# Node features as two fp16 parts in place of three bf16 parts, in the sums over sources of a graph network

**Profile.** The page is one execution under the profiler, slowest core; times in us unless marked ns, Lnnn a source line. Parts: engine busy times, 40 slices in busy tenths (PEclk is TensorE's granted clock), DMA queues, the critical chain, the costliest instruction groups (busy, mean ns, idle before and its releaser), DMA issues. The chain is left out here.

```text
span 7948.8 us, 124234 instructions
## 1 busy us (share of the span) xinstructions
PE 4702.6 (59%) x28437; PEld 3515.5 (44%) x28438; DVE 4461.4 (56%) x14642; ACT 1261.5 (16%) x4005; POOL 4309.1 (54%) x3463
## 2 busy tenths in 40 slices
PE   6589888888888888860038665532222222209696
PEld 5344455555555555540038555432222222208585
DVE  7878666666666666659532667754444444431313
ACT  0023333333333333330000000000000000000101
POOL 0046667666666667660220678777777777740000
PEclk5578867777776777665569555555555555559898
DMA  0001221211221221136527333332222222219191
GB/s 20 1 11 35 59 38 39 59 38 39 57 40 38 39 58 39 37 74 236 162 112 301 70 81 79 83 73 61 61 61 61 57 62 62 57 22 364 43 372 41
DMA packets 612266, 644.26 MB, mean 81 GB/s; under 512 B 396280, under 2 KB 549008, under 8 KB 576519
## 3 DMA queue, kind: packets, MB, share of 16 engines
q1 hardware_dynamic: 471760, 500.71, 20.1%
q0 software_dynamic: 134272, 89.36, 7.5%
q10 hardware_dynamic: 6118, 53.08, 2.0%
HBM read 425.43 MB, written 213.96 MB: 80 GB/s over the span
## 5 line engine op out<-in xcount | busy, mean ns | idle before, releaser
L374 POOL DMA_INDIRECT sorted_rows<-rows,place_i x1600 | 2093.9, 1309 | 1180.0 <-issue 608.7
L1294 POOL DMA_INDIRECT gathered_rows<-feature_table,gather_index x1600 | 2008.1, 1255 | 518.1 <-issue 473.6
L1372 PE MATMUL block_total<-attr_half,block_hot 125*128 125x65 f32 x4192 | 955.9, 421 | 1554.3 <-DMA attr_half<-in_edge_attr_dram 1544.5
L1372 PEld LDWEIGHTS block_total<-attr_half,block_hot 125*128 125x128 f32 x4192 | 912.7, 331 | 1598.4 <-issue 1391.9
L538 PE MATMUL part<-high,low 125*128 x3612 | 1405.3, 528 | 109.6 <-DVE high L414 103.3
L414 DVE TENSOR_TENSOR high<-iota_g,window_keys 125x1568 f16 x903 | 875.2, 969 | 7.4
L1330 DVE TENSOR_SCALAR block_hot<-iota_f,block_keys 125x128 f32<-125x128 f32 x2096 | 604.3, 352 | 425.2 <-PE block_total L1372 264.8
L526 PE MATMUL count_rows<-counts,lo_rows_f 128*125 128x49 f32 x3200 | 761.4, 328 | 0.0
L538 PEld LDWEIGHTS part<-high,low 125*128 x3612 | 436.8, 121 | 683.6 <-issue 613.6
L395 DVE CUSTOM_DVE_ANT_0 picked<-count_rows,oh_hi 125x49 bf16<-125x49 f32 x1600 | 314.0, 235 | 740.8 <-PE count_rows L527 647.7
L526 PEld LDWEIGHTS count_rows<-counts,lo_rows_f 128*125 128x125 f32 x3200 | 673.5, 260 | 92.4 <-issue 87.3
(11 more groups left out here) (343 smaller groups left out, 5496.3 us busy)
## 6 DMA issues: line engine op xcount, KB each, us to landing
piece_round<-slabs SPq DMA_DIRECT2D x140, 1120.0 KB, 7.2
slabs<-slab SPq DMA_DIRECT2D x20, 3920.0 KB, 19.7
piece_conv<-slabs SPq DMA_DIRECT2D x70, 1120.0 KB, 5.2
attr_half<-in_edge_attr_dram SPq DMA_DIRECT2D x262, 250.0 KB
scanned<-scan_out ACTq DMA_DIRECT2D x10, 4480.0 KB
scanned<-message_sums SPq DMA_DIRECT2D x50, 896.0 KB
sorted_rows<-rows,place_i POOLq DMA_INDIRECT x1600
gathered_rows<-feature_table,gather_index POOLq DMA_INDIRECT x1600
```

Source lines behind the costliest of these rows:

```text
L374: pool.indirect_dma_start(sorted_rows[:, :], bass.IndirectOffsetOnAxis(ap=place_i[:, h, u:u + 1], axis=0), rows[:, h, u, :], None).then_in ...
L1294: pool.indirect_dma_start(got[b][:, j, :], None, table[:, :], bass.IndirectOffsetOnAxis(ap=index[b][:, j:j + 1], axis=0)).then_inc(gathere ...
L1372: nc.tensor.matmul(total[b][:, :], hot[:, j, :], attr[j // HALF][:, j % HALF, :], start=False, stop=True, skip_group_check=True).then_inc( ...
```

**Timings so far.**

| what | value |
|---|---|
| median of three runs | 7940.66 us (7926.72 to 7977.16) |
| span of the profiled execution, first to last instruction | 7948.8 us |
| busy share of the span | PE 59%, PEld 44%, DVE 56%, ACT 16%, POOL 54% |
| matmuls of the sums over sources | 2450 in the convolution, 4900 in the gated rounds, of 28437 |
| moved by DMA over the whole span | 644.26 MB, mean 81 GB/s |
| highest rates in the 40 equal slices of the span | 364 and 372 GB/s, in the slices with most of the gated rounds' sums |

**Computes.**

```python
# layer L1, convolution: h scaled by the sender's degree, summed at the receiver (self loops added)
xn = h * rsqrt(max(deg_s, 1))[:, None]
summed = segment_sum(xn[s], r)
...
# layer L3, gated, two rounds t
msg_in = concatenate([hv[dst], hv[src], he], axis=1)
e_act = msg_in @ w_msg[t].T + b_msg[t]
a = segment_sum(e_act, dst)
hv = gru_cell(a, hv, w_ih[t], w_hh[t], b_ih[t], b_hh[t])
```

**Modification.** The features enter the sums as two fp16 parts: the rounded value, and the rest times 4096, rounded. `parts` is fp16, with 2 x 64 + 1 = 129 columns. `split_two` has a memset and three passes in place of a memset and five. After a sum, DVE multiplies the second part by 1/4096 and adds the first in one instruction; the wait between two of DVE's instructions goes with the instruction that it waited for. The table of counts stays in bf16. The order of loops, the buffers, the transfers and the queues are as before.

```diff
@@ -44,6 +44,7 @@
 TLAST = NT - (TB - 1) * P
 KB = -(-NWIN // P)
 HUGE = 3.0e38
+REST_SCALE = 4096.0
 KEY_SCALE = 1.0 / 8
 RANGES = "the ranges are worked out within the tiles"
 
@@ -836,14 +837,14 @@
     return [x & ((1 << 20) - 1) for x in v[0::2]], v[1::2]
 
 
-def split_three(step, nc, out, rest, x):
-
-    step(nc.vector.memset(out[:, :, 3 * D:3 * D + 1], 1.0))
+def split_two(step, nc, out, rest, x):
+
+
+
+    step(nc.vector.memset(out[:, :, 2 * D:2 * D + 1], 1.0))
     step(nc.vector.tensor_copy(out[:, :, 0:D], x))
     step(nc.vector.tensor_tensor(rest, x, out[:, :, 0:D], ALU.subtract))
-    step(nc.vector.tensor_copy(out[:, :, D:2 * D], rest))
-    step(nc.vector.tensor_tensor(rest, rest, out[:, :, D:2 * D], ALU.subtract))
-    step(nc.vector.tensor_copy(out[:, :, 2 * D:3 * D], rest))
+    step(nc.vector.tensor_scalar(out[:, :, D:2 * D], rest, REST_SCALE, None, ALU.mult))
 
 
 def sum_over_sources(nc, turn, slabs, parts, sums):
@@ -853,17 +854,15 @@
     PIECES = HI // PH
     BLOCKS = SPAN // P
     TURNS = NPAD // SPAN
-    PART = 3 * D + 1
+    PART = 2 * D + 1
     with Scope(nc, turn) as s:
         piece = [s.sb(f"piece{k}", [P, PH, SPAN], BF16) for k in range(PIECES)]
-        three = s.sb("three_parts", [P, 2, PART], F32)
-        partial = s.sb("partial_sum", [P, 2, D], F32)
+        halves = s.sb("two_halves", [P, 2, PART], F32)
         bank = [s.ps(f"sum_bank{b}", [P, PART]) for b in range(BLOCKS)]
         piece_in = [s.sem(f"piece_in{k}") for k in range(PIECES)]
         piece_used = s.sem("piece_used")
         block_ready = s.sem("block_ready")
         copied = s.sem("copied")
-        partial_ready = s.sem("partial_ready")
         added = s.sem("added")
         block = s.block()
 
@@ -905,21 +904,19 @@
                     n = i * (2 * BLOCKS) + c
                     act.wait_ge(block_ready, n + 1)
                     act.wait_ge(added, n + 1)
-                    nc.scalar.copy(three[:, c % 2, :], bank[c % BLOCKS][:, :]).then_inc(copied, 1)
+                    nc.scalar.copy(halves[:, c % 2, :], bank[c % BLOCKS][:, :]).then_inc(copied, 1)
 
         @block.vector
         def _(dve):
             with dve.Fori(0, TURNS // 2) as i:
                 for c in range(2 * BLOCKS):
                     n = i * (2 * BLOCKS) + c
-                    t = three[:, c % 2, :]
+                    t = halves[:, c % 2, :]
                     out = sums[:, bass.ds(n * (D + 1), D + 1)]
                     dve.wait_ge(copied, n + BLOCKS + 1)
-                    nc.vector.tensor_tensor(partial[:, c % 2, :], t[:, D:2 * D], t[:, 2 * D:3 * D], ALU.add
-                                            ).then_inc(partial_ready, 1)
-                    nc.vector.tensor_copy(out[:, D:D + 1], t[:, 3 * D:PART])
-                    dve.wait_ge(partial_ready, n + 1)
-                    nc.vector.tensor_tensor(out[:, 0:D], partial[:, c % 2, :], t[:, 0:D], ALU.add).then_inc(added, 1)
+                    nc.vector.tensor_copy(out[:, D:D + 1], t[:, 2 * D:PART])
+                    nc.vector.scalar_tensor_tensor(out[:, 0:D], t[:, D:2 * D], 1.0 / REST_SCALE, t[:, 0:D], ALU.mult,
+                                                   ALU.add).then_inc(added, 1)
 
 
 def wide(x, width=D):
@@ -1122,9 +1119,9 @@
             if by_degree is not None:
                 step(nc.vector.reciprocal(by_degree[:, :], by_degree[:, :]))
                 step(nc.vector.tensor_tensor(scaled[:, :, :], h[:, :, :], wide(by_degree[:, :]), ALU.mult))
-                split_three(step, nc, parts, tmp[:, :, :], scaled[:, :, :])
+                split_two(step, nc, parts, tmp[:, :, :], scaled[:, :, :])
             elif parts is not None:
-                split_three(step, nc, parts, tmp[:, :, :], h[:, :, :])
+                split_two(step, nc, parts, tmp[:, :, :], h[:, :, :])
 
         @block.scalar
         def _(act):
@@ -1139,7 +1136,7 @@
     CH = -(-HI // 4)
     with Scope(nc) as keep:
         h = keep.sb("conv_h", [P, HI, D], F32)
-        parts = keep.sb("conv_parts", [P, HI, 3 * D + 1], BF16)
+        parts = keep.sb("conv_parts", [P, HI, 2 * D + 1], FP16)
         rs = keep.sb("conv_rs", [P, HI], F32)
         sums = keep.sb("conv_sums", [P, NB * (D + 1)], F32)
         normalise(nc, g, "_conv", h, parts, rs)
@@ -1458,7 +1455,7 @@
 
         @block.vector
         def _(dve):
-            split_three(Serial(dve, dve_step), nc, parts, rest[:, :, :], h[:, :, :])
+            split_two(Serial(dve, dve_step), nc, parts, rest[:, :, :], h[:, :, :])
 
 
 def turn_weights(nc, g, w_msg, b_msg, w_ih, w_hh, b_ih, b_hh, weights):
@@ -1715,7 +1712,7 @@
 
     with Scope(nc) as keep:
         h = keep.sb("gated_h", [P, HI, D], F32)
-        parts = keep.sb("gated_parts", [P, HI, 3 * D + 1], BF16)
+        parts = keep.sb("gated_parts", [P, HI, 2 * D + 1], FP16)
         weights = [(keep.sb(f"w_ds{t}", [P, P], F32), keep.sb(f"we{t}", [D + 1, P], F32),
                     keep.sb(f"w_in{t}", [P, 3 * D], F32), keep.sb(f"w_hid{t}", [D + 1, 4 * D], F32))
                    for t in range(2)]
```

**Predicted.** PE was taken to bound the three sums, with the DMA next. Sums 95.3 us shorter plus splits 20.7 us shorter make 116 us, off the median of 7940.66: 7825 us, range 7800 to 7890.

**After the run.** Run time went down by 1.2%.

| | us |
|---|---|
| kernel before, median of 4 runs | 7941.34 (7926.72 to 7977.16) |
| changed kernel, median of 4 runs | 7866.44 (7810.44 to 7878.21) |
| ratio | 0.9882, 95% interval 0.9851 to 0.9912 |
| profiled execution of the changed kernel | 7856.13, span 7854.4 |

The changed kernel is 1.2% faster.

The account below looks back on a forecast made before the run.

Parts of the forecast that it names:

- The forecast's main step: In the three sums over sources: PE becomes faster than the transfers, DMA binds at 426 GB/s, 18.8 us a turn; chance 0.75.
- the DMA doesn't hold 426 GB/s: Rival in the sums: the rate stays near 368 GB/s, the sums as long as before, 7920 us; chance 0.08.
- PE's pace: Matmuls in the sums: 61.5 ns each at 129 columns, down from 86.0 at 193, so 15.8 us a turn on PE.
- the rival of the weight loads: Rival in the sums: weight loads set PE's pace, fewer columns don't help, 7920 us; chance 0.10, 0.05 of it partial.
- The point at which PE would bind: In the sums: PE binds instead of the DMA only if a matmul takes more than 73.7 ns.
- The sum's length: Each sum, first transfer to last DVE step: 6.9 + 183.1 + 0.8 + 2.2 + 0.75 = 193.7 us, 31.8 less than 225.5.
- fp16 at the price of bf16: Moving operand in the sums: fp16 costs nothing over bf16; the rival, half rate, about 8048 us or above, chance 0.03.
- The evacuation at nothing: Copying out each block's sums on ACT and DVE: cost and gain nothing, except the last block's step.
- Three passes of 3.42 us: Feature split on DVE: three passes for five save 6.9 us, three times, 20.7 us; the multiply could take 2.06.
- the rival on the slower side: Rival in the sums: PE's pauses lower the clock to 0.50, the kernel gets slower, 8048 us; chance 0.04.
- SP's waits on PE gone or short: Sign in the sums: SP's waits for PE to give pieces back, 54 and 138.6 us before, vanish or shrink.
- near 9 us or above throughout: Sign in the sums: landing times of pieces stay near 9 us or above; before, 9.4 early and 5.1 later.

Follow-up runs that it names:

- the swap: The changed kernel with its two parts in bf16 in place of fp16, columns and passes the same: 7842.81 us, ratio 0.9876 to the kernel before.
- the repeat: The changed kernel measured once more with no edit, median of 6 runs: 7836.19 us, ratio 0.9864 to the kernel before.

**Why the prediction was right.**

**The bound.** The forecast's main step held: PE goes under the pace of the transfers, and the DMA becomes the bound at the rate of its early rows. The turn was put at 18.8 us; it is 18.97. Seven pieces, 8.03 MB, in 18.97 us are 423 GB/s, held until the last microseconds of the sum. With that the rival "the DMA doesn't hold 426 GB/s" falls: the sag to 349 in the earlier trace rows was PE's, as the run of before without transfers shows too. What holds the rate at 423 GB/s, the queue, the DMA engines or the memory, no run here tells. The Trainium skill's figure of about 358 GB/s for a core's share of HBM (DMA: Bandwidth & Descriptors, section Specifications) is no bound on these transfers, which move 423 with one core at work.

**PE's pace.** Forecast 61.5 ns at 129 columns, from eight matmuls; measured 59.4. With 71.9 at 161 columns and 86.0 at 193 the three lie nearly on a straight line, so columns make the pace and the rival of the weight loads falls. The point at which PE would bind was put at 73.7 ns; the kernel with 161 columns, at 71.9, is just under it, and its sums are as long as the changed kernel's. The Trainium skill's about 81 ns for a stream of weight load and matmul pairs at 128 columns (TensorE: Matmul & The Clock Gate, section Back-to-back issue gap) is not what the run without the transfers shows: 59.4 ns, over turns of 245.

**The sum's length.** Forecast 193.7 us, measured 196.6, above the 193 to 195 us named as a sign. The terms: the last byte was put at 190.0 us after the first issue, at a steady rate, and PE's start on the last piece 0.8 us behind it; PE starts at 4307.14, 193.5 us after the first issue, so 2.7 us are missing there. From the windows, 2.04 MB have moved by 4120 and 2.17 of the 80.28 MB are left at 4300, so 76.1 MB in 180 us, 423 GB/s, and at this rate the end would come at 4305.1, 191.5 us: 1.5 us for the rate. The other 1.2 us are the end of the transfers, where the rate doesn't hold (columns as above):

```profile
4303.00:4304.00 1.00, 0.98 (x17) 0.80 (x14) 0.00 (x0) 0.00 (x0) 0.00 (x0) 1.00 1.03 430
4304.00:4305.00 1.00, 0.54 (x10) 0.55 (x11) 0.00 (x0) 0.00 (x0) 0.00 (x0) 1.00 0.90 376
4305.00:4306.00 1.00, 1.00 (x21) 1.00 (x19) 0.00 (x0) 0.00 (x0) 0.00 (x0) 1.00 0.18 72
4306.00:4307.00 1.00, 0.68 (x12) 0.50 (x9) 0.00 (x0) 0.00 (x0) 0.00 (x0) 1.00 0.04 18
```

The last 0.09 MB move behind 4305, with a DMA share of 0.18 and then 0.04: most of the 16 DMA engines are done while a few still have parts of the last piece. The last of it moves behind 4306, so from the last byte to PE's start are less than 1.14 us, and the 0.8 us forecast for that may stand. PE's 35 matmuls take the 2.2 us forecast, the tail 0.90 us in place of 0.75. So the terms mis-sized here are the rate, 426 for 423, and an end that was reckoned at the full rate. Why the engines end apart is open.

**fp16, the evacuation, the split.** fp16 at the price of bf16: shown by the swap. The evacuation at nothing: the one wait that PE's rows put down to ACT's copies is 0.8 us, between the first two turns; those at the later turns are made good at the next piece. Three passes of 3.42 us, with 3.42 taken for the multiply that changes the width: exact; the lower end of 2.06 did not come.

**The clock.** Once up, it stays at 1.00 in the sums with PE busy 7.8 to 8.7 of 10 us and pauses of 0.2 to 0.8 us. The exception is the 3 to 4 us at 0.50 behind the pause of 2.00 us, made good by the pieces after it, which PE worked off without a pause. So the rival on the slower side falls for these pauses, though not for longer ones. With one matmul in seven the clock is at 0.50 throughout and the sum is not longer; that doesn't price the full work at the lower level, and no run shows it.

**From the terms to the time.** The sums and splits gave 108.7 us where 116 were forecast, 7.3 less: the sum's 2.9 us three times, less 1.4 by which the two later sums of before were longer than the 225.5 assumed. Between the kernels' medians stand 74.9 us in the first measurement, 105.1 in the repeat on more runs; the forecast time of 7825 us lies 41 us below the first median and 11 below the second. Of these the terms of the change explain 7. In the profiled executions the rest lies in stages that the change doesn't touch, as the two tables show; for executions without a profile that is argued, not shown.

**One sign was wrong.** "SP's waits on PE gone or short" was named as a mark of the forecast. With the DMA as the bound SP still waits on PE 54 times, 115.8 us in all. The landing time, named as "near 9 us or above throughout", is 16.5 us, and fits. All seven buffers are on order or in PE's hands, so SP can issue a piece only when PE frees one, whoever is slower; a piece then queues behind some six others, 6 x 2.71 = 16.3 us. So the earlier trace rows, which the argument on the bound leaned on, show nothing about it. PE's waits for pieces and the landing times do.

**What to carry to other kernels.**

Ahead of a cut in one engine's work, find the rate of the other side where it ran free for a while (here while the buffers filled), and work out the point where the bound changes hands: everything cut beyond that point is worth next to nothing, here 32 of 64 columns. A producer that waits for a buffer is no evidence that the consumer is slow; the consumer's waits and the time to landing are. Once the transfers are the bound, the next gain is to start them earlier: loads issued ahead of the split gave another 32 us by the stages.

**What the runs showed of the hardware.**

- 1120 KB transfers on one queue moved 423 GB/s for 180 us on end (419 to 426 in windows of 10 us); in the last 2 us of such a run of transfers the rate fell to 72 and 18 GB/s.
- With 128-column weight loads in bf16, matmuls follow each other in 59.4, 71.9 and 86.0 ns at 129, 161 and 193 columns, at 129 and 193 the same with fp16 or bf16 as moving operand; a weight load is shown with 99 ns beside them.
- Bursts of 0.72 us with pauses of 2 us between left the granted clock at 0.50 (one matmul in seven); 2.2 us of work with pauses of 0.2 to 0.8 us left it at 1.00; behind one pause of 2.00 us it was at 0.50 for 3 to 4 us.
- The same instructions reached the same point at 4041.8 to 4085.8 us in four kernels on one chip. A profile each of before and after can't tell a change of 0.5% by its span alone; the sums of the changed kernel agreed to 0.3 us in two profiles.
- The kernel before has a median of 7941 us on one chip and 7862 on the other.
